# A graph attention kernel's prologue: list loads on SyncE, GpSimd's columns first, VectorE's operands in PSUM, the table awaited behind the barrier

## The diff under test

SyncE issues the loads of both lists, between the third and the fourth group of nodes, and the load of the edge line comes right behind the first group. The padded 32-bit copy of the destination list is gone; the windows read the list itself, with the first and last window's ends set by VectorE. GpSimd has three columns of each group instead of two (VectorE three instead of four), the first ones that ScalarE makes. GpSimd works on the edge line first, and the casts of the lists stand behind its first and second group. VectorE works two groups ahead, and some small operands and one vector of its dot products lie in PSUM. ScalarE calls the square root once at the start and copies the first two windows' indices within the prologue. SyncE no longer waits for the table ahead of the barrier; GpSimd does behind it.

```diff
-    NP, ON_PE, ON_POOL = 2, 4, 2
+    NP, ON_PE, ON_POOL = 2, 4, 3
...
                     load(0)
-                    load(1)
-                    sp.wait_ge(weights_in, 48)
-                    for k in range(2, NS):
-                        load(k)
-
                     sp.wait_ge(line_set, 1)
...
+                    load(1)
+                    sp.wait_ge(weights_in, 48)
+                    load(2)
+                    for s, ends in ((0, src_rows), (1, dst_rows)):
+                        for p, n in ((0, RB_P), (RB_P, RB - RB_P)):
+                            sp.dma_start(listed[p:p + n, s], ends[p:p + n]).then_inc(rows_in[s], 16)
+                    for k in range(3, NS):
+                        load(k)
...
-                    sp.dma_start(tenth(dst_pad[FRONT:FRONT + E]), tenth(dst)).then_inc(pads_out, 16)
...
-                    sp.wait_ge(table_out, 32 * NS)
...
-                    for s in range(2):
+                    def cast(s):
+
                         pool.wait_ge(rows_in[s], 32)
                         nc.gpsimd.tensor_copy(rows_f[:, s], listed[:, s]).then_inc(rows_cast[s], 1)
...
-                        pool.wait_ge(h_made, NT * k + ON_PE + ON_POOL)
+                        pool.wait_ge(h_made, NT * k + ON_POOL)
...
-                    pool.wait_ge(uv_bc_kept, 1)
-                    dots(0)
-                    dots(1)
                     pool.wait_ge(line_in, 48)
...
+                    pool.wait_ge(uv_bc_kept, 1)
+                    dots(0)
+                    cast(0)
+                    dots(1)
+                    cast(1)
                     for k in range(2, NS):
                         dots(k)
...
+                    nc.scalar.activation(warm[:], ones[:, 0:1], ACT.Sqrt).then_inc(warmed, 1)
...
+                        if k == 3:
+                            keep_src(0)
+                            act.wait_ge(src_kept, 1)
+                            for n in range(2):
+                                nc.scalar.copy(index[:, n, :], src_all[:, G * n:G * n + G]).then_inc(index_made, 1)
...
-                        nc.vector.tensor_tensor_reduce(junk[:, j % 2, :], hs[:, t, 0:F], uv_bc[:, 0, :],
+                        nc.vector.tensor_tensor_reduce(junk[:, (ON_DVE * k.c + j) % 2, :], hs[:, t, 0:F], uv_bc_ps[0:PN, 0, :],
...
+                        nc.vector.tensor_copy(odd, stats[:, :, 4:6]).then_inc(sums_linked, 1)
...
+                        if k + 2 < NS:
+                            spread(Step(k + 2))
+                        for j in range(ON_DVE):
+                            dot(Step(k), j)
+                        if k + 2 < NS:
+                            roots(Step(k + 2))
...
-                sp.dma_start(dst_wide[:, h], wide_rows(dst_pad, k)).then_inc(loaded[h], 16)
...
+                        at = dst[bass.ds(k.times(GE, -CH - HALO), (G - 1) * CH + WIDE)]
+                        sp.dma_start(dst_wide[:, h], bass.AP(tensor=at.tensor, offset=at.offset, ap=[[CH, G], [1, WIDE]])
+                                     ).then_inc(loaded[h], 16)
...
                 def body():
                     pool.sem_inc(slot_free, 1)
+                    pool.wait_ge(table_out, 32 * NS)
                     steps(pool, one)
...
-                    indices(Step(0))
-                    indices(Step(1))
```

More of the change, by code:

```diff
@@ L85, in gnn_kernel @@
     assert G * (NW - 1) < NC - 1 and NC <= G * NB - 1
[L86 to L90, removed]
+    WIDE = CH + 2 * HALO
+    FIRST = 5
     RB = (NC - 1) // 10
@@ L123, in gnn_kernel @@
         uv_bc = sb("uv_bc", [PN, 2, F], F32)
+        index = sb("index", [FULL, UNROLL, G], I32)
+        dst_wide = sb("dst_wide", [G, 2, WIDE], I32)
+        gathered = [sem(f"gathered{s}") for s in range(UNROLL)]
         rows = sb("gathered_rows", [FULL, UNROLL, G, ROW], F32)
@@ L128, in gnn_kernel @@
         assert (UNROLL - 1) * G >= TN
-        late_d = [NT * k + j for k in range(NS) for j in range(ON_PE, NT)]
+        wide_set = sem("wide_set")
+        table_out = sem("table_out")
+        late_d = [NT * k + j for k in range(NS) for j in (*range(ON_POOL), *range(ON_POOL + ON_PE, NT))]
         with ExitStack() as ctx:
@@ L139, in gnn_kernel @@
             junk = sb("junk", [PN, 2, F], F32, ctx)
+            warm = sb("warm", [128, 1], F32, ctx)
             products = sb("products", [PN, ON_POOL, F], F32, ctx)
             stats = sb("stats", [PN, NT, 6], F32, ctx)
-            nt = {k: sb(f"nt_{k}", [PN, NT], F32, ctx) for k in (
-                "sum", "gap", "sq", "gap2", "sq_all", "var", "std", "inv", "ratio", "step")}
+            nt = {k: sb(f"nt_{k}", [PN, NT], F32, ctx)[:] for k in ("gap", "gap2", "sq_all", "ratio", "step")}
+            var = sb("var", [PN, 2, NT], F32, ctx)
+            std = sb("std", [PN, 2, NT], F32, ctx)
             rstd = sb("rstd", [PN, 2, NT], F32, ctx)
@@ L162, in gnn_kernel @@
             turn_ps = ps("turn_ps", [128, NP + 1, 512], ctx)
+            norm_ps = ps("norm_ps", [PN, 512], ctx)
+            odd = norm_ps[:, 0:2 * NT].rearrange("p (t m) -> p t m", m=2)
+            nt.update({name: norm_ps[:, 2 * NT + NT * n:3 * NT + NT * n] for n, name in enumerate((
+                "sum0", "sum1", "sq", "inv"))})
             dots_ps = ps("dots_ps", [PN, ON_PE, 2], ctx)
@@ L180, in gnn_kernel @@
             src_kept = sem("src_kept", ctx)
-            chain = sem("chain", ctx)
+            sums_linked = sem("sums_linked", ctx)
+            roots_linked = sem("roots_linked", ctx)
+            index_made = sem("index_made", ctx)
             pool_product = sem("pool_product", ctx)
@@ L260, in _ @@
                     sp.dma_start(line[PN - 1:PN, 0:EP], dst[E - EP:E].rearrange("(p k) -> p k", p=1)).then_inc(line_in, 16)
-                    line_of = lambda a: a.rearrange("(p k) -> p k", p=PN)
-                    back = lambda a: a[FRONT + E:PADDED].rearrange("(p k) -> p k", p=BACK_ROWS)
-                    front = lambda a: a[0:FRONT].rearrange("(p k) -> p k", p=16)
-                    tenth = lambda a: a.rearrange("(p k) -> p k", p=10)
-                    sp.dma_start(tenth(dst_pad[FRONT:FRONT + E]), tenth(dst)).then_inc(pads_out, 16)
[L267 to L270, removed]
+                    load(1)
[6 more added lines that the diff above has]
+                        load(k)
+                    sp.wait_ge(src_set, 1)
+                    for given, into in ((src, src_all[0:LAST_E, NC - 1:NC]), (dst, last_i[:])):
+                        sp.dma_start(into, given[E - LAST_E:E].rearrange("(p a) -> p a", a=1)).then_inc(last_in, 16)
+                    line_of = lambda a: a.rearrange("(p k) -> p k", p=PN)
+                    sp.wait_ge(pads_made, 1)
                     sp.dma_start(dst16_pad[0:CH].rearrange("(p k) -> p k", p=1), pad_16[0:1, :]).then_inc(pads_out, 16)
@@ L273, in _ @@
                     sp.dma_start(dst16_pad[CH + E:].rearrange("(p k) -> p k", p=2), pad_16[1:3, 0:ends // 2]).then_inc(pads_out, 16)
-                    store(0)
-                    store(1)
-                    sp.wait_ge(pads_out, 16 * 5)
+                    sp.wait_ge(pads_out, 32)
                     sp.wait_ge(line16_made, 1)
                     sp.dma_start(line_of(dst16_pad[CH:CH + E]), line16[:]).then_inc(line16_out, 16)
-                    for k in range(2, NS):
+                    for k in range(NS):
                         store(k)
                     sp.wait_ge(line16_out, 16)
-                    sp.wait_ge(table_out, 32 * NS)
                 @block.gpsimd
@@ L356, in turn @@
                     def turn(k, q):
-                        wait(pe, h_made, k.times(NT, 2 * q + 2))
+                        wait(pe, h_made, k.times(NT, ON_POOL + 2 * q + 2))
                         for t in range(2):
@@ L380, in _, with turn_rows @@
                     pe.wait_ge(uv_kept, 1)
[L382 to L391, removed]
+                    def turn_rows(s, q, into):
+                        pe.wait_ge(rows_cast[s], 1)
+                        for b in range(5):
+                            mm = nc.tensor.transpose(into[0:CH, RB * b:RB * b + RB],
+                                                     rows_f[:, s, 5 * q + b, :], ident[0:RB, 0:RB])
+                        mm.then_inc(src_turned if s == 0 else dst_turned, 1)
                     def one(k):
@@ L400, in _ @@
                         if k == 2:
-                            turn_rows()
+                            turn_rows(0, 0, turned_rows[0])
+                        if k == 3:
+                            pe.wait_ge(wt_kept, 1)
+                            turn_rows(1, 0, turned_rows[1])
+                            turn_rows(1, 1, turned_rows[2])
+                        if k == 4:
+                            pe.wait_ge(src_kept, 1)
+                            turn_rows(0, 1, turned_rows[0])
                         one(Step(k))
@@ L410, in _ @@
                     act.dma_start(ae_bc[:], A[0, 2 * F:2 * F + FE].partition_broadcast(CH)).then_inc(weights_in, 16)
```

(129 more changed lines are left out.)

59 lines of the change are left out of this document (16 added, 43 removed).

## What the kernel has to compute

```python
h = jnp.maximum(_layernorm(x, axis=-1), 0.0)
z = h @ W.T
a_src, a_dst, a_e = (A[0, :F_OUT], A[0, F_OUT:2 * F_OUT], A[0, 2 * F_OUT:])
logits = z[src] @ a_src + z[dst] @ a_dst + e_feat @ a_e
e = jax.nn.leaky_relu(logits, 0.2)
m = jax.ops.segment_max(e, dst, num_segments=N)
ex = jnp.exp(e - m[dst])
denom = jax.ops.segment_sum(ex, dst, num_segments=N)
alpha = ex / denom[dst]
h_out = jax.ops.segment_sum(alpha[:, None] * z[src], dst, num_segments=N)
return x + h_out
```

## Where the time went without the edit

| what | value |
| --- | --- |
| time, median of 3 | 1151.79 us (1149.98 to 1151.8) |
| time of the profiled execution, and its span | 1150.6 us, 1148.8 us |
| GpSimd busy | 821.4 us (72%) |
| TensorE matmul busy | 894.5 us (78%) |
| VectorE busy | 823.8 us (72%) |
| ScalarE busy | 461.1 us (40%) |
| GpSimd's gathers in the chain that ended last | 54% of the span |
| TensorE in that chain | 9% |

### Profiler output for the unedited kernel

The page is one execution under the profiler, slowest core; times in us unless marked ns, Lnnn a source line. Parts: engine busy times, 40 slices in busy tenths (PEclk is TensorE's granted clock), DMA queues, the critical chain, the costliest instruction groups (busy, mean ns, idle before and its releaser), DMA issues.

```text
span 1148.8 us, 16837 instructions
## 1 busy us (share of the span) xinstructions
PE 894.5 (78%) x4885; PEld 720.3 (63%) x4885; DVE 823.8 (72%) x2629; ACT 461.1 (40%) x575; POOL 821.4 (72%) x897
## 2 busy tenths in 40 slices
PE   4603788887888788788788788788888788788886
PEld 3602666666666666676667576666666567666665
DVE  6864577677686777686786786786776786876864
ACT  5635253353353443343443443433533533533500
POOL 1757777777777777777777777777777777777760
PEclk9556888988989989988989898889889898898898
DMA  9576555755656656656656556557556556566540
GB/s 251 182 222 190 151 155 158 199 155 160 195 154 175 182 154 180 177 154 175 180 156 194 159 153 190 167 159 196 156 160 195 154 160 196 153 170 188 151 110 17
DMA packets 174533, 193.43 MB, mean 168 GB/s; under 512 B 124212, under 2 KB 139634, under 8 KB 173873
## 3 DMA queue, kind: packets, MB, share of 16 engines
q0 software_dynamic: 39888, 109.82, 34.5%
q1 hardware_dynamic: 131938, 82.16, 25.1%
q10 hardware_dynamic: 2682, 1.15, 0.5%
HBM read 179.97 MB, written 13.52 MB: 168 GB/s over the span
## 4 chain that ended last, share of the span: by engine, by line
POOL 54%; issue 20%; PE 9%; DVE 9%; ACT 1%; DMA 0%; POOLq 0%; DVEq 0%; ACTq 0%
POOL gathered_rows L854 54%; PE acc L895 8%; DVE wts L1060 7%; PE z_ps L928 1%; DVE ef_a L1040 1%; DMA gathered_rows<-node_table,index 0%; PE aggT_ps L920 0%; ACT agg L996 0%; PE turn_bank L912 0%; DVE o L1120 0%; DVE fall L1036 0%; ACT ex L1003 0%; DVE leaky L1105 0%; DVE below L1108 0%; DVE both L1102 0%
## 5 line engine op out<-in xcount | busy, mean ns | idle before, releaser
L854 POOL DMA_INDIRECT gathered_rows<-node_table,index x831 | 790.6, 951 | 261.2 <-issue 252.5
L895 PE MATMUL acc<-gathered_rows,wts 128*128 128x257 f32 x2814 | 747.2, 423 | 139.9 <-DVE wts L1060 127.1
L895 PEld LDWEIGHTS acc<-gathered_rows,wts 128*128 128x128 f32 x2814 | 584.2, 214 | 257.6 <-DVE wts L1060 138.3
L1060 DVE TENSOR_SCALAR wts<-held_ps,rel,ex 128x128 f32<-128x128 f32 x1407 | 452.8, 399 | 14.0 <-ACT ex L1003 13.4
L981 ACT ACTIVATE apart<-dst_bc,id_now 128x2176 bf16<-128x2176 int16 x147 | 184.1, 1315 | 8.6 <-DMA dst_wide<-dst_pad 8.1
L986 ACT ACTIVATE is_dst<-apart,one_col 128x2176 bf16<-128x2176 bf16 x147 | 184.2, 1315 | 2.1
L1003 ACT ACTIVATE ex<-below 128x17 f32<-128x17 f32 x49 | 10.7, 218 | 330.0 <-DVE below L1108 326.3
L996 ACT ACTIVATE agg<-acc,den 128x256 f32<-128x256 f32 x49 | 23.2, 473 | 272.9 <-DVE den L1070 272.9
L1083 DVE TENSOR_TENSOR r<-gathered_rows,ee 128x17 f32<-128x17 f32 x49 | 9.0, 184 | 129.2 <-DMA gathered_rows<-node_table,index 129.0
L1092 DVE TENSOR_TENSOR_SCAN fwd<-cut,turn_bank 17x191 f32<-17x191 f32 x49 | 26.4, 539 | 73.3 <-PE turn_bank L912 73.3
L1040 DVE TENSOR_TENSOR ef_a<-ef,held_ps 128x1088 f32<-128x1088 f32 x49 | 62.1, 1268 | 0.0
(11 more groups left out here) (119 smaller groups left out, 419.4 us busy)
## 6 DMA issues: line engine op xcount, KB each, us to landing
dst_bc<-dst_pad SPq DMA_DIRECT2D x49, 544.0 KB
ef<-in_edge_attr SPq DMA_DIRECT2D x48, 544.0 KB
gathered_rows<-node_table,index POOLq DMA_INDIRECT x831
x_now<-in_x SPq DMA_DIRECT2D x48, 128.0 KB, 5.4
out<-o SPq DMA_DIRECT2D x48, 128.0 KB, 2.0
node_table<-gathered_rows SPq DMA_DIRECT2D x5, 1128.8 KB
x_all<-in_x SPq DMA_DIRECT2D x10, 560.0 KB
dst_wide<-dst_pad SPq DMA_DIRECT2D x49, 17.0 KB
```

Of the source, the lines that this page charges most:

```text
L854: pool.indirect_dma_start(out=rows[:, s, j, :], **on_row(table, index[:, s, j:j + 1])).then_inc(gathered[s], 16)
L895: mm = nc.tensor.matmul(acc[:, w.c % 2, 0:F + 1], wts[:, n, :], rows[0:CH, chunk // G % UNROLL, chunk % G, 0:F + 1], start=(n == first), s ...
L1060: ins = nc.vector.tensor_scalar(wts[:, n, :], iota_ps[:, at:at + WN], rel[:, h, b:b + 1], ex[:, h, b:b + 1], ALU.is_equal, ALU.mult)
```

## Timing with the edit

About level: a run takes 0.49% less time than it did.

The kernel takes 1147.72 us (median of 10 executions, 1145.32 to 1149.85) against 1153.49 us before (median of 10). The ratio is 0.9951, with a 95% interval of 0.9939 to 0.9963. It is faster by 5.8 us (4.3 to 7.0 us by the interval), about half of the 10.8 us that were forecast. The profiled execution took 1146.8 us, its span is 1145.1 us. That of the kernel before, 1150.6 us, was near the low end of its executions (1149.98 to 1155.18 us), so the two traces lie closer together than the medians.

What follows compares the result with a forecast made beforehand. GpSimd was taken to bound the kernel once gathers begin: a prologue some 9 us shorter (53 us) plus 2 us from table and indices starts the first gather 11 us earlier, near 60 us, giving 1141 us, between 1136 and 1147 us.

Steps and rivals of the forecast that it cites:

- GpSimd's gathers bound the kernel, and the end moves with the first of them: Main loop: 831 gathers take 790.6 us, GpSimd waits there for no slot or engine; the loop and tail stay.
- The two waits for the edge lists leave GpSimd's front, so it starts near 19 us: GpSimd's prologue: waits of 12.4 and 14.7 us leave its front; first product near 19 us, not 33.87 us.
- A group of three columns on GpSimd at about 6 us: GpSimd's prologue: three columns make a group 6 us instead of about 4.6 us, so five groups cost 30 us.
- ScalarE's work, about 7 us a group, ends at 53 us, and with it the prologue: Prologue: ScalarE's own work ends at 53 us, as GpSimd's does, so the prologue ends some 9 us earlier.
- the forecast 60 us: Start of the first gather: predicted near 60 us, 11 us earlier than 70.86 us.
- The table behind the barrier and the index ahead, 2 us: Between prologue and first gather: awaiting the table behind the barrier and copying two indices ahead take another 2 us off.
- VectorE's stretched operations shrink and are slack: VectorE's prologue: operations stretched by GpSimd, 1.96 us for one of 0.17 us, should shrink, but that is slack.
- The way to the other side, loads ahead of the last node rows that delay ScalarE: Prologue: these and window loads delaying the table put the gather near 74 us, kernel 1155 us; slower by over 0.2%: 0.04.

## Afterwards

### Why the prediction had the direction right and the size wrong

**GpSimd's gathers bound the kernel, and the end moves with the first of them: right.** In the changed kernel GpSimd waits for nothing but 252.8 us of issue between 831 gathers. The first one starts at 66.19 us instead of 70.86 us, 4.7 us earlier, and the kernel is 5.8 us faster (4.3 to 7.0 us). The stretch from the first gather to the end is not as fixed as the forecast had it: it was 1077.9 to 1082.2 us in the traces of the two kernels and of six variants of the changed one, and why was not found.

**The two waits for the edge lists leave GpSimd's front, so it starts near 19 us: the start right, its worth wrong.** GpSimd's first product starts at 17.74 us instead of 33.87 us. But the 16 us did not come through, since GpSimd then waits 10.5 us for ScalarE's columns. With the casts alone put back ahead of the products, the first product starts at 27.31 us and the first gather only 0.3 us later, at 66.50 us. With the lists also loaded by ScalarE's queue the first gather started at 75.76 us, but there ScalarE itself stood 18.3 us in the issue, so what the place of the loads is worth stays open.

**The main cause of the gain is that GpSimd is no longer the last to finish a group's columns.** The last value of the table was GpSimd's, at 62.51 us; now it is ScalarE's copy of TensorE's dots, at 58.57 us, and GpSimd is done at 57.50 us. With GpSimd's columns put back in the middle of the group alone, its last sum ends at 60.79 us, 3.5 us behind ScalarE's copy, and the first gather starts at 68.56 us: 2.4 of the 4.7 us are gone, and the time, 1149.85 us against 1152.3 us, can no longer be told from no change (ratio 0.9972 to 1.0003). That is the largest part that was isolated, about half of the gain. The prediction did not count the columns' place at all, so that its direction came out is in part luck. Awaiting the table ahead of the barrier again costs 0.75 us. If the two add, 1.5 us are left that were not isolated. Candidates are a GpSimd that works early and on the edge line first, the lists' loads on SyncE, and a ScalarE that starts on the weights at 10.43 us instead of 12.63 us.

**A group of three columns on GpSimd at about 6 us: close.** It took 5.4 us (28.69 to 34.07 us).

**The step that failed: ScalarE's work, about 7 us a group, ends at 53 us, and with it the prologue.** That sum was busy time laid end to end. ScalarE's last copy of dots ended at 58.57 us, only 1 us earlier than before (59.53 us), because its order holds waits: 7.9 us for VectorE's statistics of a group (2.0 us of them for the fourth, whose node rows landed late) and 2.9 us for TensorE's dots. That copy in the kernel before (start, duration, what ran):

```profile
59.36 0.17 ACT L449 COPY gathered_rows<-dots_ps 125x4 f32<-125x4 f32 x1 [0.25 <-PE dots_ps L375]
```

The term was 5.6 us too small, nearly all of the 6.2 us by which the first gather missed the forecast 60 us. With the square roots alone moved later in ScalarE's order, those waits for statistics fell to 3.4 us and the last copy came 4.0 us earlier. The first gather came only 1.5 us earlier, at 64.71 us, as the last store then took 8.31 us to land instead of 6.29 us.

**The table behind the barrier and the index ahead, 2 us: too large.** From the last value to the first gather it took 8.35 us before (62.51 to 70.86 us) and 7.62 us now (58.57 to 66.19 us). In the changed kernel 6.29 us of that are the last store's landing. The window loads that the earlier end of the barrier lets in run beside it: with the await put back, the DMA engines were idle from 64 us, while the landing in the changed kernel came at 65.24 us. What the earlier index copy gives was not tried alone.

**VectorE's stretched operations shrink and are slack: right for those that were stretched, but another one grew.** Its dot products, with one vector now in PSUM, took at most 422 ns each instead of up to 1256 ns, and its sum of squares at most 172 ns instead of up to 1961 ns. VectorE then sat 6.4 us waiting for ScalarE's columns. One product that kept both inputs in SBUF still took up to 453 ns against a median of 161 ns, beside a cast of GpSimd's. The Trainium skill, on the page "SBUF — State Buffer" under "Who interferes with whom", says that a VectorE instruction with two SBUF inputs contends with a GpSimd instruction that reads SBUF, as its second input comes through the shared read interface. The trace agrees: the two operations with one input moved to PSUM lost their long cases, and the product that kept both did not, though no run moved an operand alone. But the fourth group's variance, which reads one small tile, took 1.12 us beside GpSimd's cast of a list (34.02 to 35.27 us) and 0.17 us in the third and the fifth group. It stands in the chain that ended last, so not all of VectorE's stretching is slack.

**The way to the other side, loads ahead of the last node rows that delay ScalarE: present, but smaller than the gain.** SyncE's list issue and the fourth group's node rows stand in the chain, with the rows landing at 31.54 us; what that cost was not isolated. The other half of it, window loads that delay the table's landing, shows as the 1.2 us between 64 and 65.24 us. The kernel became faster all the same.

### What to carry to other kernels

When an engine's waits are taken away, ask who finishes next: here GpSimd lost 27 us of waits for lists, and the last value of the table came only 4 us earlier, because ScalarE's chain had ended only 3 us before GpSimd's. Add up an engine's work with the waits that its order contains, not as busy time alone, and put first in each group the columns of the engine that needs longest after its input. An engine can be held in the issue of its DMAs (ScalarE 18.3 us with both lists), so look at that time before loads that other engines need go on the queue of an engine whose own work the stage awaits.

### What the runs showed of the hardware that was not expected

A load of 40 bytes (`last_i`) took 0.33 us to issue on SyncE in the changed kernel. With the lists on ScalarE's queue it took 2.02 us behind them, and ScalarE's issue of the two loads of one list took 12.53 us (6.64 us in the kernel before, on the same queue).

The granted clock of a stretch did not always go with TensorE's pace in the prologue. Windows of TensorE alone (length, busy time, granted clock, DMA share, GB/s) in the changed kernel, and then in the kernel that awaits the table ahead of the barrier:

```profile
48.00:58.00 10.00, 9.00 (x45) 0.50 0.68 230
```

```profile
48.00:58.00 10.00, 9.00 (x46) 1.00 0.66 224
```

The rows say 1.2 GHz for one and 2.4 GHz for the other, yet the same matmuls keep TensorE equally busy, and the 80 dot matmuls have the same median of 348 ns. In the kernel before the two did go together: the first 16 of these matmuls, from 19.7 us on, had a median of 248 ns (granted clock 1.00 from 16 to 22 us), and those from 24 us on 349 ns at 0.50. So no part of a difference between the two prologues with 348 ns is put down to the clock.
